# A two-layer graph kernel on eight cores: Dn from row products on VectorE, GpSimd and ScalarE, W2 scaled and centred in two steps

## The chip, the cores and the metric

The program runs on the 8 cores of one Trainium2 chip, each core with two of the 16 graphs. There is no traffic between cores. The time is device microseconds of the slowest core, from launch to the last output.

## What is computed

Each graph has 512 nodes with 256 features and a 512x512 matrix adj. The program normalizes x over its features and applies relu, runs a first network on it, adds the result to x, normalizes again, and runs a second one. Cut to what matters here:

```python
# first network, W is W1 or W2; H is 0 or 1
def hypergraph_conv(x, adj, W, b):
    H = (adj != 0).astype(x.dtype)
    w = adj.reshape(N, -1)[:, :C]              # adj's first row
    xw = jnp.einsum('ncd,hd->nch', x, W)
    Dn = jnp.einsum('nce,ne->nc', H, w)
    Dn = jnp.where(Dn > 0, 1.0 / Dn, 0.0)
    Be = H.sum(axis=1)
    Be = jnp.where(Be > 0, 1.0 / Be, 0.0)
    m = Be[:, :, None] * jnp.einsum('nce,nch->neh', H, xw)
    return Dn[:, :, None] * jnp.einsum('nce,neh->nch', H, m) + b

h = jax.nn.relu(hypergraph_conv(x, adj, W1, b1))
h = layer_norm(h, gamma, beta)
y = hypergraph_conv(h, adj, W2, b2) + x
# second network: scores exp(leaky_relu(...)), A = adj * exp(e), row-normalized,
# H = sum over k of (A^k X) @ Wk[k] + bk[k], three terms, relu
```

## The kernel before, in words

Each core holds both graphs (b = 0, 1) in SBUF. A graph's 512 nodes are four tiles of 128 (t or e = 0 to 3), its 256 features two (d), the 512 hidden features four (c). Products run in a rounded 32-bit format, so nearly each operand is split into a high part (`..._hi`, ScalarE, a copy that rounds) and a low part (`..._lo`, the difference, on VectorE or GpSimd), and a product is a sum of two or three.

The order of each engine is written out by hand, one list per engine, with semaphores between them; an engine runs its list strictly in order. For graph b, TensorE's steps are these:

- `flip(i)` (graph 0 alone): transposes of the 0/1 matrix `inc`, copied to `inct` by ScalarE (`flip_of`). For graph 1 `inct` is made by VectorE from a loaded transpose (`inct_of`).
- `m_part`, `m_last`: H^T h. A column of ones in `hy_hi` gives Be's count. VectorE makes `be` (`be_of`), ScalarE `m_hi`, VectorE `m_lo`.
- `u_of`: H m. Then `u_hi` (ScalarE) and `u_lo` (VectorE).
- `dn_of`: H w, 16 products of 2 columns with `w_pair`, the high and low part of adj's first row as columns (made by ScalarE's `w_hi` and GpSimd's `w_lo`). VectorE's `dn_of` sums the two and inverts in three small steps.
- `mean_of_gamma` (once): the mean of gamma W2, left in PSUM. VectorE's `centre_w2` forms gamma W2 less that mean, ScalarE and GpSimd split it (`w2_hi`, `w2_lo`).
- `z_first_of`, `z_rest_of`: u W1. VectorE's `z_of` multiplies by `dn` and adds `b1_row` (made of columns by transposes, `b1_of_columns`, copied by ScalarE's `b1_of`). ScalarE's `relu_of` follows, VectorE's `stats_of_r` and `means_of_r`, and GpSimd's `rs_of_r` (a power) for the second norm.
- `nt_of`: transposes; `nt_hi`, `nt_lo`. `y_of`: times W2; `y_hi`, `y_lo` with the norm's scale.
- `g_first_of`, `g_last_of`: H^T y; VectorE's `g_of`, then `g_hi`, `g_lo` (GpSimd). `o_of`: H g, and VectorE's `x1_of` adds it to x.
- Then the second network: `xt_of`, `y2_of`, `row_of`, `y10_of`, `p_of`, `v_of`.

The two graphs are interleaved: graph 1's first products stand between z(0) and nt(0), u(1) and dn(1) behind y(0), z(1) behind g(0). VectorE's, ScalarE's and GpSimd's lists follow that.

All loads are issued by SyncE in one order: x and adj of graph 0, `cols` (the columns of gamma, b1 and of adj's first rows), W1, W2, x and adj of graph 1, its transpose, `rest_row` (vectors spread over the partitions), and the other weights. In the profile the tiles' names lose their numbers: `y` is y10, whose space W1 and W2 share at first, `r` is r1 or r2 (m, u, g, nt), `b_row` is b1_row, `w_hi` is w1_hi or w2_hi, `c_c` is c0_c.

TensorE's list begins with a warm-up that computes nothing used:

```python
            pe.wait_ge(made_ident, 2)
            for _ in range(WARM_MATMULS):
                mm(ps[1][:, 3, 0:P], ident[:, :], ident[:, :], True, True)
            pe.wait_ge(made_ones, 4)
```

`mm` is line 633, so all products but transposes carry that line. The three `bn_aggr` steps, `memset(spacer)` and the small steps of `dn_of` on VectorE are short.

## Time and profile before

| what | us |
|---|---|
| median of 3 runs | 122.4 |
| the runs | 122.18, 122.4, 134.1 |
| profiled execution | 121.42 |
| its span, slowest core | 119.6 |
| spans of the 8 cores | 118.5 to 119.6 |
| TensorE busy | 113.1 |
| VectorE busy | 91.0 |
| ScalarE busy | 60.6 |
| GpSimd busy | 58.2 |

The span runs from the first to the last instruction of a core. The profiled execution's own time is 1.8 us above its span. All times in the rows are from the start of the span, on core 0. A row of the timeline may hold several instructions of one kind (x4); its duration is then from the first's start to the last's end. PEld are TensorE's weight loads, one for each product, that overlap products. Products are pipelined, so a product's duration is longer than its step.

### The profile page before, as it was taken

How to read it: one execution, taken by the hardware profiler on the slowest of the kernel's cores; microseconds unless marked ns; L12 is line 12 of the kernel's file. 1: busy time of each engine (PE TensorE's matmuls, PEld its weight loads, DVE VectorE, ACT ScalarE, POOL GpSimd, SP SyncE). 2: the span in 40 equal slices, each digit the busy share in tenths (PEclk: the TensorE clock that was granted, in tenths of full speed). 3: DMA queues.
4: the chain of work that ended last, by engine and by line, in shares of the span. 5: the costliest groups of instructions: out<-in, count | busy, mean ns of one | idle time of the engine just before them, and what ended most of it. 6: DMA issues, size and time to landing. Idle time of an engine off the chain costs nothing.

```text
span 119.6 us, 2336 instructions; the slowest of 8 cores (118.5 to 119.6 us)
## 1 busy us (share of the span) xinstructions
PE 113.1 (95%) x802; PEld 105.3 (88%) x802; DVE 91.0 (76%) x257; ACT 60.6 (51%) x126; POOL 58.2 (49%) x85
## 2 busy tenths in 40 slices
...
GB/s 100 182 282 305 325 332 341 212 190 311 330 131 1 5 0 0 0 0 5 0 0 3 5 0 0 0 0 0 5 0 0 0 0 0 5 0 80 98 88 88
DMA packets 5371, 10.24 MB, mean 86 GB/s; under 512 B 624, under 2 KB 1904, under 8 KB 5232
## 3 DMA queue, kind: packets, MB, share of 16 engines
...
## 4 chain that ended last, share of the span: by engine, by line
PE 75%; DVE 11%; DMA 5%; issue 3%; ACT 2%; POOL 2%; SPq 1%; POOLq 0%; DVEq 0%
PE ps L633 69%; DMA xs<-in_x 5%; PE ps L732 3%; DVE st_x L978 2%; DVE wide L1120 2%; DVE xs L1093 1%; POOL rs_x L295 1%; PE ps L654 1%; DVE hy_lo L1112 1%; PE ps L785 1%; DVE terms_s L1180 1%; DVE inc L1124 1%; DVE inct L1129 1%; DVE r L1098 1%; PE ps L823 1%
## 5 line engine op out<-in xcount | busy, mean ns | idle before, releaser
L633 PE MATMUL ps<-hy_lo,inc 128*128 128x256 f32 x96 | 22.6, 281 | 1.2 <-DVE hy_lo L1013 1.2
L633 PE MATMUL ps<-hy_hi,inc 128*128 128x258 f32 (+1 forms) x96 | 23.6, 292 | 0.0
L633 PE MATMUL ps<-w_hi,r 128*128 128x256 f32 (+1 forms) x96 | 19.4, 320 | 0.0
L633 PEld LDWEIGHTS ps<-hy_lo,inc 128*128 128x128 f32 x96 | 16.8, 189 | 1.4 <-DVE hy_lo L1013 1.4
L633 PE MATMUL ps<-r,inct 128*128 128x256 f32 x96 | 17.3, 281 | 0.0
L633 PEld LDWEIGHTS ps<-hy_hi,inc 128*128 128x128 f32 x96 | 16.9, 189 | 0.2
L633 PE MATMUL ps<-wk_hi,r 128*128 128x258 f32 (+1 forms) x64 | 16.8, 341 | 0.2 <-DVE r L1098 0.2
L633 PEld LDWEIGHTS ps<-w_hi,r 128*128 128x128 f32 x96 | 14.1, 188 | 1.3
L633 PEld LDWEIGHTS ps<-r,inct 128*128 128x128 f32 x96 | 13.9, 188 | 0.1
L633 PEld LDWEIGHTS ps<-wk_hi,r 128*128 128x128 f32 x64 | 11.1, 188 | 1.7 <-DVE r L1098 0.4
L372 POOL TENSOR_TENSOR r<-y,r 128x256 fp32r<-128x256 f32 x8 | 5.9, 762 | 12.7 <-ACT r L533 12.7
L633 PE MATMUL ps<-r,inc 128*128 128x256 f32 x64 | 11.4, 280 | 0.0
L633 PE MATMUL ps<-w_lo,r 128*128 128x256 f32 (+1 forms) x48 | 11.3, 317 | 0.0
L978 DVE BATCH_NORM_STATS2 st_x<-xs 128x6 f32<-128x256 f32 x16 | 6.2, 416 | 5.5 <-DMA xs<-in_x 5.4
L633 PE MATMUL ps<-wk_lo,r 128*128 128x258 f32 (+1 forms) x32 | 10.3, 338 | 0.0
L633 PEld LDWEIGHTS ps<-r,inc 128*128 128x128 f32 x64 | 9.8, 187 | 0.0
L426 ACT ACTIVATE hf<-xs,nb_x,rs_x 128x256 f32<-128x256 f32 x12 | 6.5, 592 | 5.6 <-DVE nb_x L991 5.6
L349 POOL TENSOR_TENSOR r<-hf,r 128x256 fp32r<-128x256 f32 x8 | 6.1, 776 | 6.5 <-ACT r L492 6.3
L292 POOL TENSOR_SCALAR v_x<-mv_x 128x4 f32<-128x4 f32 (+1 forms) x5 | 1.3, 269 | 16.2 <-DVE mv_x L984 16.2
L633 PE MATMUL ps<-inct,r 128*128 128x512 f32 x32 | 8.6, 411 | 0.5 <-ACT r L463 0.3
L633 PE MATMUL ps<-hy_hi,inct 128*128 128x258 f32 x32 | 9.0, 281 | 0.0
L633 PEld LDWEIGHTS ps<-inct,r 128*128 128x128 f32 x32 | 5.8, 188 | 2.7 <-issue 0.7
...
## 6 DMA issues: line engine op xcount, KB each, us to landing
...
```

The source lines that it names most:

```text
L292: pool.tensor_scalar(v_x[:, n, b, part], mv_x[:, n, b, part, 1], EPS_LN, 1.0, ALU.add, ALU.mult).then_inc(vx_made[n], hi_t - lo_t)
L295: pool.tensor_tensor(rs_x[:, n, b, part], v_x[:, n, b, part], minus_half[:, part], ALU.pow).then_inc(rs_made[n], hi_t - lo_t)
L349: pool.tensor_tensor(g_lo[b][:, t, :], g_f[b][:, t, :], f32(g_hi[b][:, t, :]), ALU.subtract).then_inc(g_lo_made, 1)
L372: pool.tensor_tensor(p_lo[b][:, t, :], y10[b][:, t, 0:D], f32(p_hi[b][:, t, :]), ALU.subtract).then_inc(p_lo_made, 1)
L426: act.activation(dst[b][:, t, :], xs[b][:, t, :], ACT.Relu, bias=nb_x[:, n, b, t:t + 1], scale=rs_x[:, n, b, t:t + 1]).then_inc(xl_made if ...
L633: return pe.matmul(dst, stationary, moving, start=first, stop=last, skip_group_check=True)
L654: last = pe.transpose(ps[1][:, i, col(e)], f32(inc[0][:, i, col(e)]), ident[:, :])
L732: last = pe.transpose(ps[b][:, bank_of(t), col(c)], r_f[b][:, t, col(c)], ident[:, :])
L785: last = pe.transpose(ps[b][:, h, col(2 * j + d)], xl_f[b][:, 2 * h + j, col(d)], ident[:, :])
L823: last = pe.transpose(ps[b][:, ROW_BANK, col(t)], column, ident[:, :])
L978: dve.bn_stats(st_x[:, n, b, t, :], xs[b][:, t, :]).then_inc(st_made[n], 1)
L1120: dve.tensor_tensor(e_f[b][:, t, :], e_f[b][:, t, :], adjt[b][:, t, :], ALU.mult).then_inc(a_made, 1)
```

## The change

- Dn no longer comes from TensorE. For graph 0, TensorE makes a row of adj's first row, the same in all partitions, by four transposes of columns spread out (`row_of_columns`), right behind the warm-up; the b1 row is made there too. ScalarE copies both to SBUF. For graph 1 that row is loaded (`w_row[1]`, a broadcast of 2 KB to 128 partitions). Then each of four tiles is a product of `inc` with the row, summed over the columns. For graph 0, tiles 0 and 1 are multiplied by GpSimd and summed by ScalarE, tiles 2 and 3 done by VectorE in one instruction each (`dn_terms_of`). For graph 1 VectorE does all four. `dn_of` of TensorE, `w_hi`, `w_lo` and the reduce are gone.
- W2: ScalarE multiplies by gamma (`scale_w2`), and GpSimd subtracts the mean (`centre_w2`), which ScalarE has copied to SBUF (`mean_row_of`). VectorE did both.
- `h_of` of graph 0 goes from GpSimd to ScalarE.
- `cols` is loaded from ScalarE's queue, first of all it does; the warm-up has 5 products for 14.
- Orders: w1_hi behind m_hi; u_lo of graph 0 later on VectorE; z_of(0,0) ahead of inc_of(1,1); inct of graph 1 ahead of nt_lo(0); nt_lo(1) and the statistics of r ahead of the statistics of x1; y_lo(1,0) ahead of the means.

```diff
-WARM_MATMULS = 14
+WARM_MATMULS = 5
...
+    POOL_DN = 2
...
-        B1_BANK = MEAN_BANK = 2
-        DN_BANK = (3, 2)
+        W_ROW_BANK, B1_BANK, MEAN_BANK = 2, 3, 3
...
-            sp.dma_start(cols_c[:, :], cols).then_inc(ld_cols, 16)
...
+            sp.dma_start(w_row[1][:, :], adj[1, 0:1].broadcast_to([P, C])).then_inc(ld_wr, 16)
...
-            def h_of(t):
-                pool.wait_ge(h_lo_made, done(0, t))
-                pool.tensor_scalar(h_f[0][:, t, :], h_f[0][:, t, :], rs_x[:, 0, 0, t:t + 1], None,
-                                   ALU.mult).then_inc(h_made[0], 1)
             def gamma_mean():
                 pool.wait_ge(ld_cols, 16)
                 pool.tensor_scalar(gam_mean[:, :], gam_c, 1.0 / HID, 0.0, ALU.mult, ALU.add).then_inc(made_gam, 1)
-            def w_lo():
-                pool.wait_ge(w_hi_made, 1)
-                pool.tensor_tensor(w_pair[:, :, 1], w_c, f32(w_pair[:, :, 0]), ALU.subtract).then_inc(w_lo_made, 1)
+            def dn_product_of(t):
+                pool.wait_ge(made_w_row, 1)
+                pool.wait_ge(inc_made, t + 1)
+                pool.tensor_tensor(terms_w[0][:, t, :], f32(inc[0][:, t, :]), w_row[0][:, :],
+                                   ALU.mult).then_inc(dn_product_made, 1)
+            def centre_w2(c):
+                pool.wait_ge(made_w2g, c + 1)
+                pool.wait_ge(made_mean_row, 1)
+                pool.tensor_tensor(w2_f[:, c, :], w2_f[:, c, :], mean_row[:, :], ALU.subtract).then_inc(made_w2c, 1)
...
             gamma_mean()
-            w_lo()
-            for t in range(TI):
-                h_of(t)
+            for t in range(POOL_DN):
+                dn_product_of(t)
             for d in range(TD):
                 w1_lo_of(d)
             rs_of(0, 1, 0, 4)
+            for c in range(TH):
+                centre_w2(c)
             for t in range(TI):
                 h_lo_of(1, t)
...
+            act.dma_start(cols_c[:, :], cols).then_inc(ld_cols, 16)
...
+            def w_row_of():
+                act.wait_ge(pe_row_of, 1)
+                act.activation(w_row[0][:, :], ps[1][:, W_ROW_BANK, :], ACT.Copy).then_inc(made_w_row, 1)
+            def dn_sum_of(t):
+                act.wait_ge(dn_product_made, t + 1)
+                act.activation(terms_w[0][:, t, :], terms_w[0][:, t, :], ACT.Copy,
+                               accum_out=dn_t[:, 0, 0, t:t + 1]).then_inc(dn_pool_made, 1)
+            def h_of(t):
+                act.wait_ge(h_lo_made, done(0, t))
+                act.activation(h_f[0][:, t, :], h_f[0][:, t, :], ACT.Copy,
+                               scale=rs_x[:, 0, 0, t:t + 1]).then_inc(h_made[0], 1)
+            def scale_w2(c):
+                act.wait_ge(ld_cols, 16)
+                act.wait_ge(ld_w2, 16)
+                act.activation(w2_f[:, c, :], w2_f[:, c, :], ACT.Copy, scale=gam_c[:, c:c + 1]).then_inc(made_w2g, 1)
+            def mean_row_of():
+                act.wait_ge(pe_gam, 1)
+                act.activation(mean_row[:, :], ps[1][:, MEAN_BANK, 0:D], ACT.Copy).then_inc(made_mean_row, 1)
...
+            w_row_of()
+            b1_of()
             h_hi_first_of(0)
             h_hi_first_of(1)
             flip_of(0)
             h_hi_first_of(2)
             h_hi_first_of(3)
             flip_of(1)
-            w_hi()
             flip_of(2)
             flip_of(3)
-            w1_hi_of(0)
             for t in range(TI):
                 m_hi_of(0, t)
-            w1_hi_of(1)
-            b1_of()
+            for d in range(TD):
+                w1_hi_of(d)
+            for t in range(POOL_DN):
+                dn_sum_of(t)
             for d in range(TD):
                 u_hi_of(0, d)
+            for t in range(TI):
+                h_of(t)
+            mean_row_of()
+            for c in range(TH):
+                scale_w2(c)
             norm(0, 1, 0, h_f, TI - 1)
...
+                if i == W_ROW_BANK:
+                    pe.wait_ge(made_w_row, 1)
+                if i == B1_BANK:
+                    pe.wait_ge(made_b1, 1)
...
-            def dn_of(b):
-                pe.wait_ge(w_lo_made, 1)
-                for t in range(TI):
-                    for e in range(TI):
-                        last = mm(ps[1][:, DN_BANK[b], 2 * t:2 * t + 2], inct[b][:, e, col(t)],
-                                  w_pair[:, TI * b + e, :], e == 0, e == TI - 1)
-                last.then_inc(pe_dn, 1)
...
-                mm(ps[1][:, 3, 0:P], ident[:, :], ident[:, :], True, True)
+                mm(ps[0][:, 3, 0:P], ident[:, :], ident[:, :], True, True)
+            pe.wait_ge(ld_cols, 16)
+            row_of_columns(W_ROW_BANK, w_c)
+            row_of_columns(B1_BANK, b1_c)
             pe.wait_ge(made_ones, 4)
             for i in range(TI - 1):
                 flip(i)
                 m_part(0, i)
             flip(TI - 1)
             m_last(0)
-            b1_of_columns()
             u_of(0)
-            dn_of(0)
             mean_of_gamma()
             z_first_of(0, 2)
             for t in range(2, TI):
                 z_rest_of(0, t)
-            pe.wait_ge(made_w2c, TH)
-            pe.wait_ge(dn_sum_made, 1)
+            pe.wait_ge(made_mean_row, 1)
             for i in range(TI - 1):
                 m_part(1, i)
...
             u_of(1)
-            dn_of(1)
             g_first_of(0)
             c0_of_columns()
             g_last_of(0)
             pe.wait_ge(made_c0, 1)
-            pe.wait_ge(dn_sum_made, 2)
             z_first_of(1, 2)
...
+            def dn_terms_of(b, t):
+                if b == 0:
+                    dve.wait_ge(made_w_row, 1)
+                else:
+                    dve.wait_ge(ld_wr, 16)
+                dve.wait_ge(inc_made, done(b, t))
+                dve.scalar_tensor_tensor(terms_w[b][:, t, :], f32(inc[b][:, t, :]), 1.0, w_row[b][:, :], ALU.mult,
+                                         ALU.mult, accum_out=dn_t[:, b, 0, t:t + 1]).then_inc(dn_terms_made, 1)
             def dn_of(b):
                 total, safe, inv = (dn_t[:, b, n, :] for n in range(3))
-                dve.wait_ge(pe_dn, b + 1)
-                sums = ps[1][:, DN_BANK[b], 0:2 * TI].rearrange("p (t k) -> p t k", k=2)
-                dve.tensor_reduce(total, sums, mybir.AxisListType.X, ALU.add).then_inc(dn_sum_made, 1)
-                dve.wait_ge(dn_sum_made, b + 1)
+                dve.wait_ge(dn_pool_made, POOL_DN)
+                dve.wait_ge(dn_terms_made, done(b) - POOL_DN)
...
+            for t in range(POOL_DN, TI):
+                dn_terms_of(0, t)
             stats_of(0, 1, 0)
             stats_of(0, 1, 1)
-            u_lo_of(0, 1)
+            u_lo_of(0, 0)
             stats_of(0, 1, 2)
             stats_of(0, 1, 3)
             means_of(0, 1, 0, TI)
+            u_lo_of(0, 1)
             dn_of(0)
             inc_of(1, 0)
-            centre_w2(0)
+            dve.wait_ge(made_b1, 1)
             shift_of(0, 1, 0, TI)
-            for c in range(1, TH):
-                centre_w2(c)
+            z_of(0, 0)
             inc_of(1, 1)
-            dve.wait_ge(made_b1, 1)
-            z_of(0, 0)
             z_of(0, 1)
             inc_of(1, 2)
             z_of(0, 2)
...
             z_of(0, 3)
             stats_of_r(0, 0)
             stats_of_r(0, 1)
+            for t in range(TI):
+                inct_of(1, t)
             nt_lo_of(0, 0)
             nt_lo_of(0, 1)
             stats_of_r(0, 2)
...
             means_of_r(0)
             for t in range(TI):
                 be_of(1, t)
-            inct_of(1, 0)
-            inct_of(1, 1)
-            m_lo_of(1, 0)
-            for t in range(1, TI):
-                if t + 1 < TI:
-                    inct_of(1, t + 1)
+            for t in range(TI):
                 m_lo_of(1, t)
             for t in range(TI):
                 y_lo_of(0, t)
             beta_times_w2()
             for d in range(TD):
                 u_lo_of(1, d)
+            for t in range(TI):
+                dn_terms_of(1, t)
             dn_of(1)
             for t in range(TI):
                 g_of(0, t)
...
             stats_of_r(1, 0)
             stats_of_r(1, 1)
             x1_of(0, 0)
+            nt_lo_of(1, 0)
+            stats_of_r(1, 2)
+            nt_lo_of(1, 1)
+            stats_of_r(1, 3)
+            nt_lo_of(1, 2)
+            means_of_r(1)
+            nt_lo_of(1, 3)
             stats_of(1, 0, 0)
-            for t in range(TI):
-                nt_lo_of(1, t)
-            stats_of_r(1, 2)
-            stats_of_r(1, 3)
-            means_of_r(1)
             for t in range(1, TI):
                 x1_of(0, t)
                 if t > 1:
                     stats_of(1, 0, t - 1)
             stats_of(1, 0, TI - 1)
+            y_lo_of(1, 0)
             means_of(1, 0, 0, TI)
-            for t in range(TI):
+            for t in range(1, TI):
                 y_lo_of(1, t)
             shift_of(1, 0, 0, TI)
```

The first place is TensorE's list from the warm-up to the first transposes. Before:

```order
L633 MATMUL ps<-ident 128x128 x14
L654 MATMUL ps<-ident,inc 128x128 x4
L633 MATMUL ps<-hy_hi,inc 128x258 x4
L633 MATMUL ps<-hy_lo,inc 128x256 x4
L654 MATMUL ps<-ident,inc 128x128 x4
```

And now (`ident,cols_c` are the rows of w and b1):

```order
L670 MATMUL ps<-ident 128x128 x5
L903 MATMUL ps<-ident,cols_c 128x128 x8
L695 MATMUL ps<-ident,inc 128x128 x4
L670 MATMUL ps<-hy_hi,inc 128x258 x4
L670 MATMUL ps<-hy_lo,inc 128x256 x4
```

Eight transposes that need a load stand where nine warm-up products stood. Further on in the same list, around u(0) (`inct,r_0` with 512 columns) and its followers, before:

```order
L873 MATMUL ps<-ident,cols_c 128x128 x4
L633 MATMUL ps<-inct,r_0 128x512 x16
L633 MATMUL ps<-w_pair,inct 128x2 x16
L633 MATMUL ps<-y_0,gam_mean 128x256 x4
L633 MATMUL ps<-w_hi,r_0 128x512
```

and now:

```order
L670 MATMUL ps<-inct,r_0 128x512 x16
L670 MATMUL ps<-y_0,gam_mean 128x256 x4
L670 MATMUL ps<-w_hi,r_0 128x512
L670 MATMUL ps<-w_lo,r_0 128x512
L670 MATMUL ps<-w_hi,r_0 128x512
```

The b1 transposes ahead and the 16 narrow products behind are gone. The second place is ScalarE's list from m_hi(0) (`r_0<-ps,be`) to graph 1's norm (`hf<-xs`), before:

```order
L444 ACTIVATE w_hi<-y_0 128x512
L463 ACTIVATE r_0<-ps,be 128x256 x4
L444 ACTIVATE w_hi<-y_0 128x512
L449 ACTIVATE b_row<-ps 128x512
L468 ACTIVATE r_0<-ps 128x512 x2
L426 ACTIVATE hf<-xs,nb_x,rs_x 128x256 x2
```

and now:

```order
L493 ACTIVATE r_0<-ps,be 128x256 x4
L446 ACTIVATE w_hi<-y_0 128x512 x2
L456 ACTIVATE wide,dn_t<-wide 128x512 x2
L498 ACTIVATE r_0<-ps 128x512 x2
L462 ACTIVATE hf<-hf,rs_x 128x256 x4
L474 ACTIVATE mean_row<-ps 128x256
L469 ACTIVATE y_0<-y_0,cols_c 128x256 x4
L433 ACTIVATE hf<-xs,nb_x,rs_x 128x256 x2
```

Two sums with their accumulator, four scalings of h, the mean's copy and four scalings of W2 now stand ahead of the norm. The third place is VectorE's list from y_lo(0) (`hy_lo<-ps`) to g_of(0), before:

```order
L1079 SCALAR_TENSOR_TENSOR hy_lo<-ps,rs_r,hy_hi 128x256 x4
L1160 SCALAR_TENSOR_TENSOR terms_b,c_c<-w_n,rest_row 128x512 x2
L1051 TENSOR_TENSOR r_1<-ps,r_1 128x512 x2
L1041 TENSOR_REDUCE dn_t<-ps 128x4
L1043 TENSOR_SCALAR dn_t<-dn_t 128x4
L1045 RECIPROCAL dn_t<-dn_t 128x4
L1047 SCALAR_TENSOR_TENSOR dn<-dn_t 128x4
L1087 SCALAR_TENSOR_TENSOR hf<-ps,be,c_row 128x256
```

and now:

```order
L1107 SCALAR_TENSOR_TENSOR hy_lo<-ps,rs_r,hy_hi 128x256 x4
L1188 SCALAR_TENSOR_TENSOR terms_b,c_c<-w_n,rest_row 128x512 x2
L1079 TENSOR_TENSOR r_1<-ps,r_1 128x512 x2
L1063 SCALAR_TENSOR_TENSOR wide,dn_t<-inc,w_row 128x512 x4
L1071 TENSOR_SCALAR dn_t<-dn_t 128x4
L1073 RECIPROCAL dn_t<-dn_t 128x4
L1075 SCALAR_TENSOR_TENSOR dn<-dn_t 128x4
L1115 SCALAR_TENSOR_TENSOR hf<-ps,be,c_row 128x256
```

Four products with a sum of 512 columns take the place of one small reduce, ahead of g_of.

## Rows read from the trace of the kernel before

**Rows 1.** The page: part 1 (busy us), part 4, and GB/s of part 2.

```profile
PE 113.1 (95%) x802; PEld 105.3 (88%) x802; DVE 91.0 (76%) x257; ACT 60.6 (51%) x126; POOL 58.2 (49%) x85
...
GB/s 100 182 282 305 325 332 341 212 190 311 330 131 1 5 0 0 0 0 5 0 0 3 5 0 0 0 0 0 5 0 0 0 0 0 5 0 80 98 88 88
...
PE 75%; DVE 11%; DMA 5%; issue 3%; ACT 2%; POOL 2%; SPq 1%; POOLq 0%; DVEq 0%
```

**Rows 2.** Busy time by stretch: PE, PEld, DVE, ACT, POOL (instructions), clock, DMA, GB/s.

```profile
23.00:70.00 47.00, 46.82 (x342) 43.79 (x341) 38.22 (x104) 25.24 (x53) 30.20 (x39) 1.00 0.21 66
70.00:86.00 16.00, 16.00 (x113) 14.75 (x112) 14.87 (x41) 12.56 (x28) 6.75 (x9) 1.00 0.00 0
```

**Rows 3.** Timeline to 9 us: start, us, engine, line, what, [idle <-releaser].

```profile
0.73 0.39 SPq L235 DMA_DIRECT2D xs<-in_x  x1
...
3.40 0.75 DVE L978 BATCH_NORM_STATS2 st_x<-xs 128x6 f32<-128x256 f32 x2 [3.40 <-DMA xs<-in_x]
...
6.09 0.91 ACT L433 ACTIVATE hy_hi<-hf,rs_x 128x256 fp32r<-128x256 f32 x2 [3.87 <-POOL rs_x L295]
...
7.44 0.75 DVE L978 BATCH_NORM_STATS2 st_x<-xs 128x6 f32<-128x256 f32 x2 [2.01 <-DMA xs<-in_x]
...
8.90 0.74 PE L633 MATMUL ps<-hy_lo,inc 128*128 128x256 f32 x4 [1.15 <-DVE hy_lo L1013]
```

**Rows 4.** DMA issues: what, count, KB each, median us to landing.

```profile
cols_c<-in_cols SPq DMA_DIRECT2D x1, 8.0 KB, 6.5
```

**Rows 5.** Busy time by stretch, in the warm-up, columns as in rows 2.

```profile
2.60:3.60 1.00, 1.00 (x7) 1.00 (x6) 0.20 (x1) 0.00 (x0) 0.00 (x0) 1.00 1.03 338
5.60:6.60 1.00, 1.00 (x12) 1.00 (x11) 0.00 (x0) 0.51 (x2) 0.40 (x1) 1.00 0.80 193
```

**Rows 6.** Timeline, 13 to 21 us.

```profile
13.38 0.62 ACT L444 ACTIVATE w_hi<-y 128x512 fp32r<-128x512 f32 x1
...
14.51 4.30 PE L633 MATMUL ps<-inct,r 128*128 128x512 f32 x16 [0.28 <-ACT r L463]
...
15.44 2.54 POOL L328 TENSOR_TENSOR w_lo<-y,w_hi 128x512 fp32r<-128x512 f32 x2
...
18.43 1.98 PEld L633 LDWEIGHTS ps<-w_pair,inct 128*128 128x128 f32 x16
...
20.32 1.60 PEld L633 LDWEIGHTS ps<-y,gam_mean 128*128 128x128 f32 x8
```

**Rows 7.** Timeline, 23 to 34 us.

```profile
23.45 1.09 ACT L426 ACTIVATE hf<-xs,nb_x,rs_x 128x256 f32<-128x256 f32 x2 [4.00 <-DVE nb_x L991]
...
26.53 1.66 POOL L307 TENSOR_TENSOR hy_lo<-hf,hy_hi 128x256 fp32r<-128x256 f32 x2 [0.16 <-ACT hy_hi L453]
...
27.68 0.65 PE L633 MATMUL ps<-hy_hi,inc 128*128 128x258 f32 x4
...
28.75 1.14 ACT L478 ACTIVATE wide<-wide 128x512 f32<-128x512 f32 x2
...
31.80 1.29 DVE L1073 TENSOR_TENSOR r<-ps,r 128x512 fp32r<-128x512 f32 x2 [1.97 <-ACT r L482]
...
33.14 1.19 PE L633 MATMUL ps<-w_hi,r 128*128 128x256 f32 x8
```

**Rows 8.** The tiles of VectorE's sums: ns min/median/max, first and last start.

```profile
L1160 DVE SCALAR_TENSOR_TENSOR terms_b<-w_n,rest_row x2: 958/1030/1102, 41.5 to 42.5; 128x512 f32<-128x512 f32 x2
...
L1171 DVE SCALAR_TENSOR_TENSOR terms_s<-wv_n,rest_row x4: 415/651/890, 49.0 to 51.9; 128x256 f32<-128x256 f32 x4
```

**Rows 9.** Timeline, 44 to 69 us.

```profile
44.88 0.37 PE L633 MATMUL ps<-hy_hi,inc 128*128 128x256 f32 x1
...
48.62 0.48 DVE L1087 SCALAR_TENSOR_TENSOR hf<-ps,be,c_row 128x256 f32<-128x256 f32 x1 [2.78 <-ACT c_row L572]
...
66.45 0.49 DVE L1079 SCALAR_TENSOR_TENSOR hy_lo<-ps,rs_r,hy_hi 128x256 fp32r<-128x256 f32 x1 [0.93 <-ACT hy_hi L487]
...
68.44 0.60 PE L785 MATMUL ps<-ident,hf 128*128 128x128 f32 x4
```

More of the change, by code:

```diff
@@ L134, in build @@
         b1_row = sb("b1_row", [HID], F32)
+        w_row = per_graph("w_row", [C], F32)
+        mean_row = sb("mean_row", [D], F32)
         rest_row = sb("rest_row", [REST], F32)
@@ L170, in build @@
             sem(n) for n in ("made_half", "made_ones", "made_ident", "made_bk"))
-        pe_gam, pe_c0, pe_b1, pe_dn = sem("pe_gam"), sem("pe_c0"), sem("pe_b1"), sem("pe_dn")
-        made_gam, made_b1, w_hi_made, w_lo_made = (
-            sem(n) for n in ("made_gam", "made_b1", "w_hi_made", "w_lo_made"))
+        made_w2g, made_mean_row = sem("made_w2g"), sem("made_mean_row")
+        pe_gam, pe_c0, pe_row_of = sem("pe_gam"), sem("pe_c0"), sem("pe_row_of")
+        made_gam, made_w_row, made_b1 = (sem(n) for n in ("made_gam", "made_w_row", "made_b1"))
         made_w2c, made_c0c, made_c0, made_ce, made_wks = (
@@ L198, in build @@
             sem(n) for n in ("cnt_made", "be_made", "m_hi_made", "m_lo_made", "u_hi_made", "u_lo_made"))
-        dn_sum_made, dn_safe_made, dn_inv_made, dn_made = (
-            sem(n) for n in ("dn_sum_made", "dn_safe_made", "dn_inv_made", "dn_made"))
+        dn_product_made, dn_pool_made, dn_terms_made, dn_safe_made, dn_inv_made, dn_made = (
+            sem(n) for n in ("dn_product_made", "dn_pool_made", "dn_terms_made",
+                                    "dn_safe_made", "dn_inv_made", "dn_made"))
         z_made, r_made, nt_hi_made, nt_lo_made, y_hi_made, y_lo_made = (
@@ L866, in v_of, with row_of_columns @@
                     last.then_inc(pe_v, 1)
-            def b1_of_columns():
-                pe.wait_ge(ld_cols, 16)
-                pe.wait_ge(inct_made, B1_BANK + 1)
+            def row_of_columns(bank, columns):
                 for c in range(TH):
-                    last = pe.transpose(ps[1][:, B1_BANK, col(c)], b1_c[:, c:c + 1].broadcast_to([P, P]), ident[:, :])
-                last.then_inc(pe_b1, 1)
+                    last = pe.transpose(ps[1][:, bank, col(c)], columns[:, c:c + 1].broadcast_to([P, P]), ident[:, :])
+                last.then_inc(pe_row_of, 1)
             def mean_of_gamma():
```

22 lines of the change are left out of this document (6 added, 16 removed).

## The prediction

> **What bounds the kernel now.** I read the page first. TensorE is busy for 95% of the span and holds 75% of the chain that ended last [rows 1]. The busy time by stretch then shows TensorE busy for 46.82 of the 47 us from 23 to 70 and for all of 70 to 86; VectorE is nearly as full only in the second of these [rows 2]. Before 8.9 us, however, a load sets the time: the second half of x lands, its statistics start at 7.44, and the first low part lets TensorE go at 8.90 [rows 3]. So work taken off TensorE after 8.9 us shortens the span, until another engine's list becomes the longer one. That is what has to be followed.
>
> **Start.** The chain through x at 8.90 stays. Warm-up shrinks from 14 to 5 products (two passes each); eight transposes follow, for w and b1. They wait for `cols`, now issued from ScalarE's queue at about 0.7 us. For its landing I have two bounds: x took 2.67 us from issue to use (0.73 to 3.40), and `cols`, queued behind other loads, took 6.5 from issue to landing [rows 3, 4]. I take the first: landed near 3.5. TensorE then has the rows near 5, ScalarE's two copies (0.6 each, as the 0.62 of a 128x512 one in rows 6) end before its first real work at 6.09 [rows 3], and nothing is late. At 6.5 us, landing at 7.2, the copies end near 9.0, the first high and low parts near 10, and the start costs about 1.1 us. Moving 128 small pieces ahead of x may cost some of x's time: 0 to 0.4, I take 0.2.
>
> **First chain of products.** `w1_hi_of(0)` stood on ScalarE at 13.38, ahead of the scaled copies m_hi, for which `u_of(0)` waited until 14.51 [rows 6]. It now stands behind them. m_hi can start up to 0.5 earlier; four in a row pace the products, and I take 0.4. The four b1 transposes ahead of `u_of(0)` lay in that wait and give nothing more. Then `dn_of(0)` goes: from its first weight load at 18.43 to the next group's at 20.32 are 1.89 us for 16 products [rows 6]. On ScalarE, dn_sum_of needs two products of GpSimd. At the 1.27 us of a 128x512 operation there (2.54 for two [rows 6]) they are ready by 13, and w1_lo ends near 18.3, still ahead of z. ScalarE ends dn_sum_of near 17.6 if each takes 0.7 (bounds: 0.52, the step of a plain relu in 1.14 for two [rows 7], and 1.03, a VectorE product with its sum [rows 8]); `u_hi` starts at 17.6, in time, since mean_of_gamma holds TensorE from 18.0 to 19.6. On VectorE two sums of 1.03 are put ahead of u_lo; the two u_lo end near 19.4 and 21.3, while z needs them near 20.6 and 21.9. So TensorE goes from mean_of_gamma to the end of z(0) in the 7.36 us that it took before (20.32 to 27.68), and ends at 18.03 + 7.36 = 25.4 [rows 6, 7].
>
> **Where that is first given back.** Four `h_of` (0.455), mean_row (0.38) and four `scale_w2` (0.455, all by the scaled copy of rows 3: 0.91 for two) stand on ScalarE ahead of the norm of graph 1: from 19.0 they end at 23.0, where the norm started at 23.45 before. Its list to the last relu is unchanged and takes 6.4 us (23.45 to 29.89): it ends near 29.4, 0.5 earlier [rows 7]. GpSimd does `centre_w2` between its power (ends 22.0) and h_lo: 4 x 0.8, to 25.2, then the four h_lo, to 28.3; a 128x256 operation there is 0.83 by the 1.66 for two, and h_lo ended at 28.19 before [rows 7]. From the end of z(0) to `y_of` TensorE's list took 5.46 (27.68 to 33.14). Started at 25.4 it has each h_lo 0.3 late or in time, and reaches `y_of` at 31.1 against 33.14 [rows 7]. **Gain 2.0.** centre_w2 has left VectorE, which pays there for most of the two sums. VectorE's inct of graph 1, moved to about 28.4, needs a load; the seven slices up to 20.9 us moved 1867 GB/s x 2.99 us = 5.58 MB [rows 1], more than the 5.2 MB queued through it, and the added row (0.26 MB, 0.8 us at 311 to 330 GB/s) still lands it before 22. SP issues one more and one fewer load, 0.43 us each way.
>
> **The second `dn_of`.** From 33.14 to the first product of g(0) at 44.88 TensorE took 11.74, with 1.9 of `dn_of(1)` and the 0.2 of idle time of rows 2 in them, so g(0) starts at 40.7: **there the gain is 4.1 us** [rows 7, 9]. It can't be kept. VectorE went from its first nt_lo at 31.80 to the first beta sum at 41.5 in 9.7 us, with 1.5 of inct among m_lo [rows 7, 8]. The nt_hi of graph 0 now begins at 29.4 and inct ends near 30.2, so it starts there, and is through at 38.5. Then it must do the two beta sums (2.03), u_lo (1.28), **four more sums**, the three small dn steps (0.62) and only then `g_of(0,0)`, before at 48.62 after 2.78 us of idle time [rows 9]. A sum costs 1.03 by the row of its size; for 256 columns the same operation took between 0.41 and 0.89 [rows 8], so a 512 one may take 0.75. That gives 4.1 or 3.0 us, and g_of at 46.5 or 45.4. **Here the gain is 2.1 to 3.2.** For z(1), which TensorE finishes at 50.3 at best, the last g_lo(0) comes as late, so `o_of(0,0)` waits 0 to 0.8.
>
> One page of the Trainium skill, "SBUF — State Buffer", section on the shared port, says that a VectorE operation with two SBUF inputs and a GpSimd operation that reads SBUF hold one port pair in turn, each blocking the other. The spread from 0.41 to 0.89 agrees with it. By it, three of the four sums run after GpSimd's skip additions are over, at the price without a wait, and g_of would gain 3.0; by the 1.03 of the row alone it gains 2.1.
>
> **On to 70 us.** From g_of to the end of y_lo(1) VectorE's list is only re-ordered: nt_lo is set ahead of x1, so `y_of(1)` isn't held. Before, this took from 48.62 to 66.94, and y_lo(1,3) came after 0.93 us of waiting for TensorE [rows 9]; with 17.4 us of work it ends at 63.9 or 62.8. TensorE has then its last g products of 1.7 us to do, and g(1) ends at 65.6 or 64.6 against 68.44 [rows 9]: **a gain of 2.8 to 3.8.** From here each engine's list is the old one. VectorE (14.87 of 16 us) and TensorE move earlier together [rows 2]; GpSimd, whose skip additions follow its power, less so by up to 1, which costs at most 0.3 on o_of(1). Nothing between 70 us and the end waits for a load or anything else that stays.
>
> **Sum.** I take 3.1, nearer the 1.03 since that is the row of the same size, less 0.2 for x: 2.9. The profiled execution took 121.42 (span 119.6, 1.8 around it), so 118.5. The runs shown took 122.18, 122.40 and, once, 134.1; the first two are 0.8 to 1.0 above it; against their level of 122.3 the forecast is **119.4 us**.
>
> **Rivals.**
> 1. All 32 products are gained, with the 0.4: 4.2 us, 118.1. For it: TensorE is full from 23 us on. Against: VectorE has 3.0 to 4.1 us of sums in graph 1 where it idled 2.78. Chance 0.08.
> 2. VectorE gives back more, because its sums cost 1.1, or ScalarE's 19 to 29.4 us list is 1 us longer (its accumulation and scaled copies at the upper bound): the late relus, then nt_lo, y_lo and g_of all follow. Gain 1.0 to 2.2: 120.1 to 121.3. Chance 0.22.
> 3. `cols` lands late (7.2 us), which takes 1.1 us of the gain: 120.5. Small pieces beside large ones are for it, an empty queue against it. Chance 0.09.
> 4. TensorE stays at its lower speed, the one that ends on the other side. The granted clock reads 1.00, the 2.4 GHz level, in every stretch, yet the warm-up's passes ran 7 in the us from 2.6 and 12 in that from 5.6 [rows 5]. With fewer of them and a gap before the first real work, the quick rate may come later. Up to 8.9 it costs nothing, as TensorE waits there. After 8.9 each us at the low rate loses 1 - 7/12 = 0.42 us, so the 2.9 are lost when it lasts to 15.8, and beyond 21.6 the kernel is over 2% slower (124.8 us). The page "TensorE: Matmul & The Clock Gate", section on what is actually happening, of the Trainium skill says that slow is the default and activity lifts it; by that rule this would come. Against: TensorE is busy most of 1.6 to 5.3 us still. A short form (up to 12 us) costs 1.3, to 120.8. Chance 0.09 for no gain or a small one, 0.05 for slower.
>
> **Numbers.** My forecast, 118.3 to 120.1, has 0.47. Measurements of this kernel tell about 2% (2.4 us) from no change. Faster by over that is most of the forecast (0.44) and rival 1: 0.52. Slower holds rival 4's tail and what I haven't seen, 0.08. The rest, 0.40, is within 2%. The range for 8 in 10 runs from 117.9 (rival 1) to 122.2 (rivals 2, 3, short 4).
>
> **What would show it.** Right: no gap between u_of(0) and mean_of_gamma; y_of near 31; g(0) near 40.7; VectorE without idle time from the beta sums to z_of(1), sums of 0.75 to 1.03; g(1) ending near 65.5. Wrong: first low-part product later than 9.1; passes still 7 per us after 8.9; z or graph 1's products waiting for ScalarE or GpSimd; any new wait after 70 us.

## The result, and the profile after

The changed kernel takes 123.15 us (median of 16 runs, 122.06 to 123.93), the one before 122.31 in the runs beside it: a ratio of 1.0073 (95% interval 1.0041 to 1.0104). It is 0.7% slower, within the 2% called the same; 119.4 was forecast, with 122.2 as the range's upper end. Some executions of either kernel have two to four cores at a mean clock of 0.84 to 0.94 and take some per cent longer; each ratio here is of the others, which leaves four of eleven runs of the kernel before for e9 and e10, and none of e2's seven.

The page of the changed kernel's profiled execution, parts 1, 2 (the TensorE clock in tenths) and 4, beside [rows 1]:

```profile
PE 111.4 (91%) x756; PEld 102.9 (85%) x756; DVE 98.6 (81%) x263; ACT 65.8 (54%) x139; POOL 60.8 (50%) x86
...
PEclk9995599999999999999999999999999999999999
...
PE 63%; DVE 18%; DMA 5%; POOL 5%; issue 4%; ACT 1%; SPq 1%; POOLq 0%; DVEq 0%
```

TensorE is busy 1.7 us less than before, yet the span grew from 119.6 to 121.7, and the chain passes through TensorE for 63% of it, not 75%. The rest went to VectorE (18% for 11%) and GpSimd (5% for 2%): the kernel now waits for the two engines that got the work. The clock line, all 9 before, now has two slices at half speed. The cores' spans and mean clocks part the two losses:

```profile
core 0: 121.7 us, clock 0.970
...
core 4: 120.0 us, clock 0.997
```

Core 0 is the slowest and the one that was at the lower level longest. Core 4 had the full clock and should have gained all that was forecast; its 120.0 lies above all the cores of before (118.5 to 119.6). So there is a loss of the clock, which seven of the eight cores have here (in all 16 runs it is 53 of 128, one to seven in each), and a larger one, which core 4 shows alone: 2.9 us were to be gained and none was.

**Core 0, the clock.** Its timeline (start, us, engine, line, what, idle time and releaser), beside [rows 3]:

```profile
3.74 0.75 DVE L1005 BATCH_NORM_STATS2 st_x<-xs 128x6 f32<-128x256 f32 x2 [3.74 <-DMA xs<-in_x]
...
3.95 1.64 PE L903 MATMUL ps<-ident,cols_c 128*128 128x128 f32 x8
...
7.03 0.72 PE L670 MATMUL ps<-hy_hi,inc 128*128 128x258 f32 x4 [0.49 <-ACT hy_hi L440]
...
8.14 0.75 DVE L1005 BATCH_NORM_STATS2 st_x<-xs 128x6 f32<-128x256 f32 x2 [2.37 <-DMA xs<-in_x]
...
9.60 1.23 PE L670 MATMUL ps<-hy_lo,inc 128*128 128x256 f32 x4 [1.86 <-DVE hy_lo L1040]
```

`cols` was there by 3.95, when the warm-up left TensorE free (I had taken 3.5). At 7.03 four high-part products took 0.72 us, the time of the full level (e1's core 2, below, took 1.20 for them). The second half of x came at 8.14, and at 9.60 the first four low-part products took 1.23 us, not 0.74: the lower level. By stretch (PE, PEld, DVE, ACT, POOL, clock, DMA, GB/s), core 0:

```profile
5.60:6.60 1.00, 0.63 (x4) 0.42 (x4) 0.17 (x1) 0.87 (x3) 0.74 (x1) 1.00 0.86 223
7.60:8.80 1.20, 0.14 (x2) 0.00 (x0) 0.66 (x2) 0.17 (x1) 0.00 (x0) 0.89 1.05 340
8.80:9.80 1.00, 0.20 (x1) 0.20 (x2) 0.96 (x7) 0.00 (x0) 0.31 (x2) 0.50 1.05 342
...
12.00:14.00 2.00, 2.00 (x12) 2.00 (x11) 2.00 (x2) 0.31 (x1) 1.85 (x2) 0.50 1.00 289
14.00:16.00 2.00, 2.00 (x15) 2.00 (x13) 0.47 (x2) 0.60 (x1) 0.00 (x0) 0.66 1.05 291
16.00:18.00 2.00, 1.66 (x12) 1.29 (x10) 1.41 (x10) 1.75 (x5) 0.00 (x0) 1.00 0.95 349
```

TensorE was little busy from 5.6 us on (0.63 of the first us, 0.14 of 1.2 from 7.6), then the granted clock fell to 0.50, which is the 1.2 GHz level, and came back in the stretch from 14 to 16. In between, 12 passes fill 2 us. Before, 26 to 30 passes ran in the 3.2 us from 8.8, on every core; here 11, and 25 on core 4. Core 0's `u_of(0)` starts at 17.47, core 4's at 15.69; of the 1.8 between them 0.9 is x's (8.14 against 7.26), and the other 0.9 is what the clock cost beyond core 4's own loss.

**Core 4, the work.** Its chain in order of time (start, us, what), at the full clock:

```profile
11.86 1.49 DVE hy_lo L1040
13.36 0.35 DVE inc L1023
...
17.29 3.50 DVE wide L1063 x4
...
24.61 3.33 POOL y L329 x4
...
35.15 12.56 PE ps L670 x88
47.71 0.22 PE ps L919 x2
...
68.48 0.43 PE ps L817 x4
...
72.06 0.82 DVE terms_s L1208 x2
...
72.90 0.85 DVE terms_s L1208 x2
...
91.43 25.45 PE ps L670 x192
```

`y_of` starts at 35.15, where [rows 7] have 33.14 and I had forecast 31.1: 4 us of the forecast are gone here. On this core `u_of(0)` is 1.6 later than forecast (15.69 for 14.1), z(0) ends 1.7 later (27.10 for 25.4), and the rest comes between z(0) and `y_of`. In the chain of the kernel before, the same 88 products start at 33.38 (a timeline counts starts that still overlap the transposes) and, with the 16 of `dn_of(1)` among them, the c0 products come at 47.95. So TensorE takes 12.56 here and took 14.57: the second `dn_of` (1.9) is off the path, as forecast. The first one's is too: from `u_of(0)` to the end of z(0) are 11.4 us (15.69 to 27.10), before 13.2 (14.51 to 27.68). g(1)'s transposes come at 68.48 against 68.60 in that chain, the last long block at 91.43 against 91.04. In sum: 1.8 lost ahead of `y_of`, 1.9 gained by 68 us, 0.5 lost behind it.

Where the 1.8 comes from shows in core 0's timeline (columns as above; core 4's durations are alike):

```profile
11.15 2.69 POOL L322 TENSOR_TENSOR wide<-inc,w_row 128x512 f32<-128x512 f32 x2
11.25 2.88 DVE L1040 SCALAR_TENSOR_TENSOR hy_lo<-hf,rs_x,hy_hi 128x256 fp32r<-128x256 f32 x2
...
19.01 3.00 POOL L333 TENSOR_TENSOR w_lo<-y,w_hi 128x512 fp32r<-128x512 f32 x2 [5.17 <-ACT w_hi L446]
19.07 1.79 DVE L1063 SCALAR_TENSOR_TENSOR wide<-inc,w_row 128x512 f32<-128x512 f32 x1
19.33 0.64 ACT L456 ACTIVATE wide<-wide 128x512 f32<-128x512 f32 x1
19.85 0.21 ACT L456 ACTIVATION_READ_ACCUMULATOR wide<-wide 128x1 f32 x1
20.79 1.76 DVE L1063 SCALAR_TENSOR_TENSOR wide<-inc,w_row 128x512 f32<-128x512 f32 x1
```

Beside GpSimd's product two h_lo take 2.88 us, 1.44 each; beside its w1_lo a sum takes 1.79 and 1.76. The sums' row gives the price when GpSimd is out of the way (core 4; ns min/median/max, first and last start):

```profile
L1063 DVE SCALAR_TENSOR_TENSOR wide<-inc,w_row x6: 681/710/1798, 17.3 to 48.0; 128x512 f32<-128x512 f32 x6
```

The four of graph 1 are near 0.7, the two of graph 0 at 1.8. What TensorE waited for (us, times, longest), core 0:

```profile
PE ps L670 <- DVE hy_lo L1040: 1.9, 1, 1.9
...
PE ps L670 <- POOL hy_lo L310: 1.3, 1, 1.3
...
PE ps L670 <- ACT r L512: 0.8, 1, 0.8
```

The first is x's. The second is h_lo(1), late behind `centre_w2`. The third stands at `y_of(0,0)`, which needs the high and the low part of the transposed relu of graph 0. The list names ScalarE's copy of the fourth tile (`nt_hi`, L512), which `y_of(0,0)` doesn't ask for; it is VectorE's `nt_lo`, late behind `inct`, that ends this wait (shown at e5). Neither size was in the forecast.

### The profile page after: what moved, and what is told of

Its sections match the earlier page's. It is cut to its first block, busy times and chain, and to the rows that moved or that the text cites. A ratio compares the mean times of both kernels' runs of the same rounds, so it can differ in the third digit from the quotient of the medians.

```text
span 121.7 us, 2284 instructions; the slowest of 8 cores (119.7 to 121.7 us)
## 1 busy us (share of the span) xinstructions
PE 111.4 (91%) x756; PEld 102.9 (85%) x756; DVE 98.6 (81%) x263; ACT 65.8 (54%) x139; POOL 60.8 (50%) x86
## 4 chain that ended last, share of the span: by engine, by line
PE 63%; DVE 18%; DMA 5%; POOL 5%; issue 4%; ACT 1%; SPq 1%; POOLq 0%; DVEq 0%
PE ps L670 57%; DMA xs<-in_x 5%; PE ps L764 3%; DVE st_x L1005 3%; DVE wide L1063 3%; POOL y L329 3%; PE ps L695 2%; DVE wide L1148 2%; DVE xs L1121 1%; DVE terms_s L1208 1%; POOL rs_x L298 1%; DVE hy_lo L1140 1%; POOL hy_lo L310 1%; PE ps L817 1%; DVE inc L1152 1%
## 5 line engine op out<-in xcount | busy, mean ns | idle before, releaser
L670 PE MATMUL ps<-hy_lo,inc 128*128 128x256 f32 x96 | 23.8, 297 | 3.2 <-DVE hy_lo L1040 1.9
L670 PE MATMUL ps<-hy_hi,inc 128*128 128x258 f32 (+1 forms) x96 | 24.5, 304 | 0.5 <-ACT hy_hi L440 0.5
L670 PEld LDWEIGHTS ps<-hy_lo,inc 128*128 128x128 f32 x96 | 18.0, 205 | 3.7 <-DVE hy_lo L1040 2.1
L670 PEld LDWEIGHTS ps<-hy_hi,inc 128*128 128x128 f32 x96 | 17.7, 200 | 1.0 <-issue 0.7
L670 PE MATMUL ps<-w_lo,r 128*128 128x256 f32 (+1 forms) x48 | 11.4, 319 | 0.0
L670 PE MATMUL ps<-r,inc 128*128 128x256 f32 x64 | 11.4, 280 | 0.0
L670 PEld LDWEIGHTS ps<-w_lo,r 128*128 128x128 f32 x48 | 7.4, 190 | 0.6
```

The costliest lines, as they stand in the source:

```text
L670: return pe.matmul(dst, stationary, moving, start=first, stop=last, skip_group_check=True)
```

## The experiments

Each was timed beside the kernel before on the same chip. My theory at the start: **A**, the short warm-up leaves TensorE at its lower level beyond 8.9 us; **B**, GpSimd's two products hold VectorE's h_lo of graph 0; **C**, `inct` of graph 1 ahead of nt_lo(0) holds nt_lo(0), and with it `y_of(0)`; **D**, W2 on GpSimd holds h_lo(1). e5 builds on e4, e8 on e5, e9 and e10 each on e8, so that each step has its own price; e6 is e4 with one part undone, and e1 and e7 start from the kernel before.

**e1: the kernel before with the short warm-up.**

```diff
-WARM_MATMULS = 14
+WARM_MATMULS = 5
```

> The kernel before, with 5 warm-up products in place of 14 and nothing else changed. Theory: it is the shorter activity at the start that lets the granted clock of TensorE fall to 0.50 near 8.7 us on some cores of the changed kernel, so here some cores also show a mean clock under 0.99 and products at the half level between about 8.7 and 15 us, and the time is 0.5 to 1.5 us above before. Rival: the clock falls because of the waits that the change makes later (the wait for the transposed tile near 12 us); then all cores stay at 0.995 or more here and the time is that of before within 0.3%.

Measured 123.81 us (123.25 to 124.52) against 121.57, ratio 1.0205 (1.0171 to 1.0239): 2.5 us from this line alone (2.2 between the medians), more than the 0.5 to 1.5 expected; the interval has 2% in it. Core 2, the slowest (122.0), by stretch:

```profile
10.00:12.00 2.00, 2.00 (x11) 2.00 (x11) 1.89 (x6) 1.59 (x4) 0.71 (x2) 1.00 0.92 313
12.00:14.00 2.00, 2.00 (x12) 2.00 (x12) 0.07 (x1) 0.15 (x2) 1.91 (x3) 1.00 1.02 305
14.00:16.00 2.00, 2.00 (x20) 2.00 (x19) 0.45 (x4) 1.22 (x3) 1.94 (x3) 1.00 1.03 364
```

TensorE is full from 10 us on, with 11 and 12 passes in 2 us, and 20 from 14 on. Its `u_of(0)` starts at 16.87, before at 14.51 [rows 6]: 2.36 us, of which x accounts for 0.3. The granted clock reads 1.00 throughout, which I had expected below 0.99: ahead of its first change the record doesn't tell the level, only the passes per us do, as in the warm-up of [rows 5]. A is right in kind, in two forms. On e1's core 2 the full rate came only near 14 us: four high-part products at 6.70 took 1.20 us, the lower level. The changed kernel, with 8 transposes behind the 5 products, had risen by 7.03 and then fell back.

**e2: the changed kernel with four more products ahead of the first transposes of `inc`**, where TensorE had been busy 0.63 of a us.

```diff
             row_of_columns(B1_BANK, b1_c)
+            for _ in range(4):
+                mm(ps[0][:, 3, 0:P], ident[:, :], ident[:, :], True, True)
```

> The changed kernel with four more warm-up products on the unused bank between the b1 transposes and the first flip, so that TensorE is busy until about 6.5 us as before. Clock theory: every core keeps a granted clock of 0.995 or more, spans of all cores come together near 120.0, and the time falls by 1 to 1.5 us, to about 1.00 of before; no more, since cores with a full clock already take 120.0. If the clock were not the matter, the mean time stays at 1.007 of before and clocks of 0.97 to 0.986 stay.

There is no ratio, and the expected time can't be judged. What can be read are the four to six cores of each of the 7 runs that are not near 0.85: all read 0.994 to 1.000 and take 118.8 to 120.7, where 53 of the changed kernel's 128 read 0.969 to 0.986 and take up to 122.1. The clock is mended; what core 4 showed is not.

**e3 and e4: GpSimd's products after VectorE's last inc, without and with the four products of e2.**

```diff
                 pool.wait_ge(made_w_row, 1)
-                pool.wait_ge(inc_made, t + 1)
+                pool.wait_ge(inc_made, TI)
```

> The changed kernel, with GpSimd's two products for Dn held until the fourth inc tile is made (one wait changed), so that they run beside VectorE's work from PSUM and not beside its h_lo and inc of SBUF. Port theory: VectorE's last two h_lo of graph 0 take 0.9 us in place of 2.9, inc(0,3) comes near 11.8 and not 13.4, TensorE's wait of 1.0 us at the fourth flip is gone, u(0) starts near 14.2 to 14.5 on cores with a full clock (15.7 now). At the end 0.8 to 1.4 us of it are kept. Rival: the long h_lo comes from something else, and nothing moves by more than 0.3 us.

> Both edits, the four more warm-up products and GpSimd's Dn products held until the fourth inc tile. If the two losses are separate they add: all cores at full clock, u(0) near 14.3, time 2.0 to 2.7 us under the changed kernel, 0.985 to 0.99 of before.

e3: 121.71 us (120.3 to 123.67), ratio 1.0003 (0.9972 to 1.0035). e4: 120.63 (120.31 to 121.24), 0.9937 (0.9912 to 0.9962). Between them stands only the fill: 1.1 us at the median, 0.8 by the ratios. In e3 cores at 0.986 took 119.4 to 120.6 and those at the full clock 117.2 to 118.6; in e4 none is below 0.994. So A holds inside the changed kernel, too. One thing in it is open: 20 of 96 cores fell in e3's 12 runs, not 53 of 128, and none in its profiled execution, in which x's second half came at 6.0 to 7.6 us and not at 7.0 to 8.4. A longer wait for x may decide which cores fall; that was not tried.

B holds as well. In e3's profile (core 4, full clock, x at 7.57) the two h_lo take 0.89, not 2.88:

```profile
10.68 0.89 DVE L1040 SCALAR_TENSOR_TENSOR hy_lo<-hf,rs_x,hy_hi 128x256 fp32r<-128x256 f32 x2
```

The sums of graph 0 begin at 15.87, in the changed kernel's core 4 (x at 7.26) at 17.29, so 1.7 us earlier for the same x, by one wait moved. The changed kernel's cores at the full clock took 119.0 to 120.9 in its 16 runs, about 2 us more than e3's. In e4 the two gains together are 1.7 us by the ratios, less than the 2.0 to 2.7 expected: TensorE's waits for h_lo(1) (1.3) and at `y_of(0,0)` (0.8) are left as they were.

**e5: e4 with `inct` of graph 1 back among the m_lo.**

```diff
-            for t in range(TI):
-                inct_of(1, t)
             nt_lo_of(0, 0)
...
+            inct_of(1, 0)
+            inct_of(1, 1)
+            m_lo_of(1, 0)
...
```

> The kernel of e4 (filled warm-up, GpSimd's Dn products late) with one order undone: inct of graph 1 is made among m_lo(1) again and not ahead of nt_lo(0). Theory: TensorE's wait of 0.8 us for nt_lo(0,0) at the start of y_of(0), which began at 33.2 in e4, is gone, y_of starts near 32.4, and u(1) waits 0.2 to 0.4 for inct as before. Net 0.4 to 0.7 us under e4 (120.6), so 119.9 to 120.2. Rival: nt_lo isn't held by inct but by the late relus, and nothing is gained.

119.87 us (119.63 to 120.87, and once 129.51), ratio 0.9878 (0.9844 to 0.9912), 0.7 us better than e4. The wait of 0.8 at `y_of(0,0)` is gone from the list, the one of 1.3 is still there. C holds. Its rows in the changed kernel, core 0's timeline, show what I had mis-sized:

```profile
32.56 3.38 POOL L349 TENSOR_TENSOR w_lo<-y,w_hi 128x256 fp32r<-128x256 f32 x4
32.69 3.54 DVE L1028 TENSOR_SCALAR inct<-adjt 128x512 fp32r<-128x512 f32 x4
...
36.15 1.27 DVE L1101 TENSOR_TENSOR r<-ps,r 128x512 fp32r<-128x512 f32 x2
```

Four inct take 3.54, 0.88 each, beside w2_lo on GpSimd; I had 1.8 for the four. Only then come the first two nt_lo, and `y_of` starts at 36.93 on this core.

**e6: e4 with W2 centred on VectorE again, as before the change.**

> The kernel of e4 with W2's part undone: VectorE forms gamma W2 less the mean from PSUM in four operations again, ScalarE's four scalings and the mean's copy and GpSimd's four subtractions are gone. Theory: GpSimd's 3.3 us of centring hold h_lo(1) and so TensorE's wait of 1.3 us; without them it is gone, h_lo(1) starts 2 to 3 us earlier, and 1.0 to 1.3 us are gained at the transposes near 29.5, if VectorE's 1.7 us more ahead of z_of(0) don't hold the relus. The time is 119.4 to 120.2. Rival: the relus, not h_lo, are the bound there, and the time stays within 0.3 us of e4's 120.6.

Taken out were the four `scale_w2`, the mean's copy and GpSimd's `centre_w2`; VectorE's four came back. `inct` still stands ahead of nt_lo(0), as in e4. 119.78 us (119.49 to 119.97), ratio 0.9859 (0.9838 to 0.988), 0.85 better than e4. The wait for h_lo(1) is gone, but the one at `y_of(0,0)`, where nt_lo(0) waits behind `inct`, has grown:

```profile
PE ps L665 <- ACT r L510: 1.4, 1, 1.4
```

D holds in part: two lists, GpSimd's and VectorE's, are late by nearly the same, and mending one shows the other.

**e7: the kernel before, with the second `dn_of` alone taken off TensorE** (the loaded row and four sums on VectorE in graph 1, nothing else).

> The kernel before with Dn of graph 1 alone changed: its row of adj is loaded as a broadcast, VectorE makes the four products with their sums between u_lo(1) and the small steps, and TensorE's 16 narrow products of graph 1 are gone. Nothing of the start is touched. Theory: the sums take 0.7 us each when GpSimd is idle, c0 on TensorE comes 1.9 us earlier and all behind it, 1.3 to 1.9 us are kept, 0.985 to 0.99 of before, more than the whole changed kernel gives. Rival: the late g_of gives back over 1 us of it, and it is 0.992 or more.

120.23 us (119.94 to 120.81), ratio 0.9903 (0.9879 to 0.9927): this part by itself gains 1.2 us, a little under the 1.3 to 1.9 expected. The chain of its slowest core:

```profile
46.24 0.22 PE ps L893 x2
...
66.89 0.44 PE ps L788 x4
```

The c0 products start at 46.24, 1.7 before the 47.95 of the kernel before, and g(1)'s transposes at 66.89, 1.7 before its 68.60. So VectorE's four sums made neither g(0) nor z(1) wait. The other 0.5 is lost at 70 us, as in the changed kernel: the two sums of `score_constant` take 0.82 and 0.85 in the chain there. Their tile's rows (ns min/median/max, starts), of the kernel before and then of the changed one:

```profile
L1180 DVE SCALAR_TENSOR_TENSOR terms_s<-rest_row x2: 424/435/446, 72.1 to 72.6; 128x256 f32<-128x256 f32 x2
```

```profile
L1208 DVE SCALAR_TENSOR_TENSOR terms_s<-rest_row x2: 839/856/873, 73.8 to 74.7; 128x256 f32<-128x256 f32 x2
```

GpSimd's skip additions tell why. Before, the last of them came after a gap of 0.45 us, and VectorE's second sum was under way when it began; it was the addition that took longer (0.90, where three in a row took 2.12):

```profile
72.71 0.90 POOL L349 TENSOR_TENSOR r<-hf,r 128x256 fp32r<-128x256 f32 x1 [0.45 <-ACT r L492]
```

In the changed kernel's timeline they run without a gap, with both sums beside them:

```profile
72.21 3.02 POOL L354 TENSOR_TENSOR r<-hf,r 128x256 fp32r<-128x256 f32 x4
```

**e8: e5 with VectorE's statistics of graph 1 ahead of its two sums of graph 0.**

```diff
+            for t in range(TI):
+                stats_of(0, 1, t)
+            means_of(0, 1, 0, TI)
+            u_lo_of(0, 0)
+            u_lo_of(0, 1)
             for t in range(POOL_DN, TI):
                 dn_terms_of(0, t)
-            stats_of(0, 1, 0)
...
```

> The kernel of e5 with VectorE's list around u_lo(0) in another order: the four statistics of x of graph 1 and their means first, then the two u_lo(0), then the two Dn sums, which then run when GpSimd's w1_lo is over. Theory: the sums, 1.75 us each beside w1_lo, take 0.7 to 1.0, the means come 2.5 to 3.5 us earlier and with them GpSimd's power; but u_lo may be late for z by up to 0.5 and dn for z_of. TensorE's wait for h_lo(1) falls from 1.3 to under 0.5 us, and the time is 0.6 to 1.2 us under e5. Rival: GpSimd's centring waits for ScalarE's scaled W2 and not for the power, and less than 0.3 us is gained.

118.83 us (118.57 to 119.2), ratio 0.979 (0.9767 to 0.9814), 1.0 us better than e5 and ahead of the kernel before by 2.1% (the interval has 2% in it). The timeline of its core 2:

```profile
15.53 2.56 POOL L333 TENSOR_TENSOR w_lo<-y,w_hi 128x512 fp32r<-128x512 f32 x2 [1.23 <-ACT w_hi L446]
...
19.55 0.68 DVE L1065 SCALAR_TENSOR_TENSOR wide<-inc,w_row 128x512 f32<-128x512 f32 x1
...
21.25 3.32 POOL L329 TENSOR_TENSOR y<-y,mean_row 128x256 f32<-128x256 f32 x4 [1.73 <-ACT y L469]
```

The same two sums (the second as long as this) cost 1.3 instead of 3.5 us, since w1_lo is over; w1_lo itself is 1.28 each, not 1.50. `centre_w2` starts at 21.25, not 24.6 or 26.4, and TensorE no longer waits for h_lo(1). By the bracket in its row, `centre_w2` now waits for ScalarE's scaled W2 and no longer for the power. `y_of` starts at 31.01 in the chain and 30.77 in the timeline; the forecast had 31.1 there, for another order of VectorE's list.

**e9: e8 with `score_constant` moved ahead of y_lo(1,0).**

```diff
+            score_constant()
             y_lo_of(1, 0)
...
             g_of(1, 3)
-            score_constant()
```

> The kernel of e8 with VectorE's score_constant (two sums over 256 columns and a small step) moved from behind g_of(1,3), where GpSimd's g_lo runs and it took 0.86 us for each sum (0.43 before the change), to ahead of y_lo(1,0), where GpSimd is idle. Port theory: the sums take 0.42 there, TensorE still gets y_lo(1) in time, y2_lo and the scores come 1.0 to 2.0 us earlier, and 0.5 to 1.5 us are gained to the end, 117.4 to 118.3 beside 118.83. Rival: the means, which now come 1 us later, hold the norm and xt_of instead, and nothing or less than 0.3 us is gained.

119.24 us (119.11 to 119.56), 0.982 (0.9784 to 0.9855). Nothing gained, perhaps 0.3 lost, though e8 ran on another chip and the intervals overlap; the rival that was written down came true: what stands behind it on VectorE, the means of the last norm, is now late (the two sums themselves are back at 0.41), and the norm's power and ScalarE's norm come into the chain instead.

**e10: e8 with W2 as before the change, too (e6's edit on e8).**

> The kernel of e8 with W2's part undone too (VectorE centres W2 from PSUM). In e6 that gained 0.85 us over e4 because GpSimd's centring held h_lo(1); in e8 TensorE no longer waits for h_lo(1). Theory: so here the undoing gives nothing on that side and costs VectorE's 1.7 us ahead of z_of(0), the time is 118.8 to 119.6. Rival: the split costs in itself, and 0.5 us or more are gained.

118.33 us (118.27 to 118.52), ratio 0.9746 (0.9709 to 0.9783), the best version, faster than the kernel before by 2.5%. It is 0.9 better than e9 beside it and 0.5 better than e8, which ran on another chip and whose interval overlaps; nothing or a loss was expected, so here too the rival came true. Its chain (x at 7.72) and, below, e8's (x at 7.28), from `y_of` to c0:

```profile
31.45 6.23 PE ps L665 x50
37.75 6.50 PE ps L665 x38
```

```profile
31.01 5.75 PE ps L670 x48
...
36.95 0.70 PE ps L670 x2
...
37.83 6.48 PE ps L670 x38
```

`y_of` starts 0.44 later in e10, as x does. TensorE then needs 12.8 us for 88 products in e10 and 13.3 in e8, which halts twice for short. That is where the 0.5 goes. Both halts stand at the first products of `u_of(1)`, which take m(1) and its `inct`; which of them comes late in e8 was not tried.

## Why the forecast was wrong, step by step

The ratios, in steps of one edit (one of 0.001 is 0.12 us; each is against the kernel before on the same chip, and the steps between chips are the less certain ones):

```
changed                      1.0073
 + late Dn (B), e3            1.0003   -0.9 us
 + fill (A), e4               0.9937   -0.8 us
 + inct back (C), e5          0.9878   -0.7 us
 + statistics first, e8       0.9790   -1.1 us
 + W2 back, e10               0.9746   -0.5 us
```

That is 4.0 us in placements, fill and W2, with TensorE's saving of 32 products the same throughout. At the 122.31 us of the kernel before, 0.9746 is 119.2 us. That this is near the 119.4 of the forecast is partly luck: I had 4.1 us gained at g(0) and 1.0 given back to VectorE by 70 us; e8's chain is 3.6 ahead there (its block of 48 products starts at 44.53, before at 48.17), nothing is given back at `g_of`, and 0.5 is lost at 70 us. The forecast priced the two `dn_of` rightly and what carries their work wrongly.

- **Bound, and price of `dn_of`: right.** The second takes 1.9 off the path, as the 14.57 and 12.56 us from `y_of` to c0 and e7 show, and the first about as much.
- **"Start": `cols` right, x open, clock missed.** The columns were there by 3.95, the first half of x 0.3 later, at 3.74. Its second half, for which I took 0.2, came 0.7 later on core 0, and 1.3 at the median of eight cores (7.8 for 6.5); but e3 and e4, with the same loads, have 7.0 and 6.9, and e1, with the old ones, 6.8, so most of it belongs to the execution. Rival 4, at 0.14, came true on seven of eight cores of the profiled execution in a form that I hadn't written down: not a quick rate that comes late, but one that is lost again while TensorE waits. Its cost in the changed kernel is 0.8 to 1.1 us by e3 and e4. I had held "TensorE is busy most of 1.6 to 5.3 us still" against it; but the level was lost after 5.6 us, and the fill that mended it lies there: with it TensorE is busy for all of 5.6 to 7.6 (e4, core 0), and waits as before afterwards. The Trainium skill, "TensorE: Matmul & The Clock Gate", section "What's actually happening", makes slow the default and lets activity lift it, which e1 bears out; that it falls back when idle agrees only roughly, since TensorE was busy for 1.93 of the 3.8 us from 5.0 to 8.8 here.
- **"First chain of products": the step that failed most.** GpSimd's two products were only asked whether they are ready by 13 us. They are (2.7 us for two), but VectorE's h_lo beside them go from 0.44 to 1.44, inc(0,3) comes some 2 us late and `u_of(0)` at 15.69 on core 4, not 14.1. e3 takes back 1.7 of it on a core at the full clock.
- **"Two sums of 1.03 are put ahead of u_lo": mis-sized, and the wrong follower watched.** They took 1.8 each. I asked for u_lo, which was in time, and not for the statistics behind them, on which GpSimd's power and so `centre_w2` hang. Put at 22.0, `centre_w2` began at 24.6. Its own 3.3 was priced well (3.2). This cost 1.1 us (e8).
- **"VectorE's inct of graph 1, moved to about 28.4": mis-sized.** Forecast to end near 30.2, four at 0.45; it took 0.88 each beside w2_lo, held nt_lo(0) and cost 0.7 (e5).
- **ScalarE's list: right.** Sum steps are 0.6, scaled copies 0.42 for the 0.455 taken, and none of the work added to it is among TensorE's waits. It is next in line, though: in e8 `centre_w2` waits for it.
- **"The second dn_of" can't be kept: wrong on the other side.** I let VectorE give back 0.9 to 2.0 at `g_of`, and more behind it. The sums without GpSimd cost near 0.7, as the low end had it, and from `y_of` to the end of g(1) the changed kernel takes 33.3 us (35.15 to 68.48) where I had 34.4 (31.1 to 65.5) and before 35.3. TensorE didn't wait for them at all, in e7 either.
- **"Nothing between 70 us and the end": wrong by 0.5.** `score_constant`'s sums doubled beside GpSimd. Rival 2, a longer list on VectorE, comes nearest to what happened, in another place and by another cause.

The steps that failed on VectorE have one root; the clock has another. The Trainium skill's "SBUF — State Buffer", section "Who interferes with whom", says that a VectorE operation with two SBUF inputs and a GpSimd operation that reads SBUF exclude each other instruction by instruction. The prediction applied that to the four sums of graph 1, where it was to bring a gain and did, and to none of the places where an operation had been put on GpSimd or ahead of a busy GpSimd. The rows agree there as well, roughly: 1.79 is the sum's 0.68 and most of one 1.3 us GpSimd operation, and two h_lo with two products took 2.9 us where they take 0.89 alone (e3). The inct has one SBUF input and doubled too.
